# The own rows ahead of the last product group, natural rows last, and two softmax parts joined at the end

## The diff under test

- The stream: the small tiles' own blocks and their degrees now come before the last four product blocks of the fourth group; all six natural blocks come last. The loads of the inside scores come earlier.
- The 128 x 128 inside blocks of the small tiles have a transfer of their own (`sadj`), and GpSimd only masks them.
- TensorE: the own products before the last product group, the third group's scores and the small transposes before the last product, the small chain in the gaps of the dense one; all `keep_busy` matmuls are gone.
- Softmax: the inside exponentials are taken against the inside maximum alone. The outside part keeps its own maximum and sum. Both are scaled to a common maximum at the end by `outw` and the new `share`.
- The small tiles' results are made and stored first, the dense ones last.

```diff
     STREAM = chunk("product", 0, range(GROUPS)) + chunk("own", DG, LARGE)
     STREAM += mixed(chunk("product", 1, range(GROUPS)), degrees_of(0)) + chunk("product", 3, LARGE)
     STREAM += degrees_of(1) + chunk("product", 2, range(DG + 2)) + degrees_of(2)
-    STREAM += chunk("product", 2, range(DG + 2, GROUPS)) + mixed(chunk("product", 3, SMALL), degrees_of(3))
-    NATURAL = [(0, 1), (1, 1), (2, 0), (2, 1), (3, 0), (3, 1)]
-    STREAM += chunk("own", DG, SMALL[:2]) + [("natural", i, h) for i, h in NATURAL[:QT]] + chunk("own", DG, SMALL[2:])
-    STREAM += degrees_of(DG) + [("natural", i, h) for i, h in NATURAL[QT:]]
+    STREAM += chunk("product", 2, range(DG + 2, GROUPS)) + chunk("own", DG, SMALL) + degrees_of(DG)
+    STREAM += mixed(chunk("product", 3, SMALL), degrees_of(3))
+    NATURAL = [(0, 1), (1, 1), (2, 1), (3, 1), (2, 0), (3, 0)]
+    STREAM += [("natural", i, h) for i, h in NATURAL]
-    INSIDE_AT = [STREAM.index(("degree", DG + 1, 2)), STREAM.index(("own", DG, DG + 1))]
+    INSIDE_AT = [STREAM.index(("product", 2, DG)), STREAM.index(("product", 2, DG + 3))]
...
+                            for u in range(QT):
+                                sp.dma_start(sadj[:, u, :], adj_own[QT + u, :, DN + u * P:DN + (u + 1) * P]).then_inc(sadj_loaded, 16)
                         half = slice(INSIDE_AT.index(n) * DN // 2, (INSIDE_AT.index(n) + 1) * DN // 2)
...
+                sp.dma_start(out[QT:2 * QT].rearrange("t p f -> p t f"), fin[:, QT:2 * QT, :]).then_inc(stored, 16)
+                sp.wait_ge(fin_ready, 2 * QT)
                 sp.dma_start(out[0:QT].rearrange("t p f -> p t f"), fin[:, 0:QT, :]).then_inc(stored, 16)
-                sp.wait_ge(fin_ready, 2 * QT)
...
                     power(xmean, rstd, GT * r, GT * (r + 1), var_ready, GT * (r + 1), rstd_ready)
-                power(xmean, rstd, DT - GT, DT, var_ready, DT, rstd_ready)
-                keys_low(0)
-                keys_low(1)
-                power(xmean, rstd, DT, DT + QT, var_ready, DT + QT, rstd_ready)
-                keys_low(2)
-                keys_low(3)
-                mask_own(QT)
+                pool.wait_ge(sadj_loaded, 16 * QT)
+                pool.wait_ge(rstd_ready, DG - 1)
+                for u in range(QT):
+                    block_own(u)
+                pool.wait_ge(sadj_ready, QT)
+                power(xmean, rstd, DT, DT + QT, ovar_ready, QT, own_rstd_ready)
                 pool.wait_ge(sn_hi_ready, 1)
                 nc.gpsimd.tensor_tensor(sn[:, :, F:2 * F], xk[:, DT:DT + QT, :], sn[:, :, 0:F].bitcast(F32),
                                         ALU.subtract).then_inc(sn_lo_ready, 1)
+                keys_low(0)
+                power(xmean, rstd, DT - GT, DT, var_ready, DT, rstd_ready)
+                keys_low(1)
+                keys_low(2)
+                pool.wait_ge(kn_lo_ready, 3)
+                mask_own(QT)
                 mask_own(QT + 1)
+                pool.wait_ge(masked, QT)
+                keys_low(3)
                 for part in range(2):
-                    power(fmean, frstd, QT * part, QT * (part + 1), fvar_ready, QT * (part + 1), frstd_ready)
+                    power(fmean, frstd, QT * (1 - part), QT * (2 - part), fvar_ready, QT * (part + 1), frstd_ready)
...
                     if (r, g) == (2, DG + 2):
                         keys_and_scores(0)
                         keys_and_scores(1)
-                    if (r, g) == (3, DG + 2):
+                    if (r, g) == (3, DG):
+                        for group in SMALL:
+                            own_second(group)
+                    if (r, g) == (3, DG + 1):
                         transpose_keys(2)
+                    if (r, g) == (3, DG + 3):
+                        keys_and_scores(2)
...
-                keys_and_scores(2)
-                own_second(DG)
-                own_second(DG + 1)
-                transpose_keys(DG - 1)
-                keep_busy(O_BANK, tT_hi[:, 0, 0:P], tT_hi[:, 0, :], 20)
-                keys_and_scores(DG - 1)
                 pe.wait_ge(scores, 6)
                 query_constants(CONST_BANK, 0, (kT_hi, kT_lo)).then_inc(const_ps, 1)
-                own_second(DG + 2)
-                own_second(DG + 3)
+                pe.wait_ge(sT_lo_ready, 1)
+                query_products(OWN_BANK, (sT_hi, sT_lo), st_ps)
+                small_scores()
+                transpose_keys(DG - 1)
+                small_probs()
+                keys_and_scores(DG - 1)
+                small_weighted()
                 for i in range(PT):
                     transpose_probs(i)
+                pe.wait_ge(su_lo_ready, 1)
+                values(OWN_BANK, (suT_hi, suT_lo), so_ps)
                 for i in range(2 * DG):
                     weighted_keys(i)
                     if i + PT < 2 * DG:
                         transpose_probs(i + PT)
-                    if i == 3:
...
-                keep_busy(PT_BANK[2], tT_hi[:, 0, 0:P], tT_hi[:, 0, :], 36)
-                small_probs()
-                keep_busy(PT_BANK[2], tT_hi[:, 0, 0:P], tT_hi[:, 0, :], 8)
-                small_weighted()
-                keep_busy(PT_BANK[2], tT_hi[:, 0, 0:P], tT_hi[:, 0, :], 8)
-                pe.wait_ge(su_lo_ready, 1)
-                values(OWN_BANK, (suT_hi, suT_lo), so_ps)
...
+                def outside_weights():
                     act.wait_ge(out_step, 3)
                     nc.scalar.activation(zweight[:], zweight[:], ACT.Exp, scale=2 * NEG).then_inc(out_weights, 1)
-                    act.wait_ge(smax_step, 4)
+                def shares(cols, step, done):
+                    act.wait_ge(step, 3)
+                    nc.scalar.activation(outw[:, cols], dm[:, cols], ACT.Exp)
+                    nc.scalar.activation(share[:, cols], share[:, cols], ACT.Exp).then_inc(done, 1)
+                def small_probs_exp():
+                    act.wait_ge(sbias_ready, 1)
                     for u in range(QT):
                         nc.scalar.activation(sp_[:, u, :], sp_[:, u, :], ACT.Exp, scale=2.0, bias=bias[:, QT + u:QT + u + 1],
                                              accum_out=zs[:, QT + u:QT + u + 1]).then_inc(sprobs, 1)
-                    nc.scalar.activation(outw[:, QT:2 * QT], dm[:, QT:2 * QT], ACT.Exp).then_inc(sout_exp, 1)
...
+                    if item == ("own", DG, DG):
+                        take_sums(2)
                     if item == ("product", 3, DG):
-                        take_sums(2)
-                    if item == ("degree", DG + 2, 3):
                         keys_hi(2)
-                rows_hi(0)
+                    if item == ("degree", DG + 3, 3):
+                        rows_hi(0)
+                hi(sT_hi[:], ps[:, OWN_BANK, :].rearrange("p (k w) -> p k w", k=KT), sT_ps, 1, sT_hi_ready)
+                nc.scalar.copy(sn[:, :, 0:F], xk[:, DT:DT + QT, :]).then_inc(sn_hi_ready, 1)
                 rows_hi(1)
+                queries_hi(OWN_BANK, stT_hi, st_ps, st_hi_ready)
+                rows_hi(2)
+                exp_outside(0)
                 keys_hi(DG - 1)
-                exp_outside(0)
+                small_probs_exp()
                 exp_outside(1)
-                act.wait_ge(max_step, 4)
+                hi(spT_hi[:], ps[:, OWN_BANK, 0:QW], spT_ps, 1, spT_hi_ready)
+                act.wait_ge(bias_ready, 1)
                 for c in range(2):
                     for e in range(QT):
                         exp_inside(c, e)
+                hi(suT_hi[:], ps[:, OWN_BANK, :].rearrange("p (k w) -> p k w", k=KT), su_ps, 1, su_hi_ready)
                 for i in range(2 * DG):
                     if i >= PT:
                         act.wait_ge(pu_done, i - PT + 1)
...
                     if i in (1, 2):
                         for e in range(QT):
                             exp_inside(i + 1, e)
-                    if i == 2:
-                        nc.scalar.activation(outw[:, 0:QT], dm[:, 0:QT], ACT.Exp).then_inc(out_exp, 1)
-                    if i in (3, 4):
-                        rows_hi(i - 1)
-                hi(sT_hi[:], ps[:, OWN_BANK, :].rearrange("p (k w) -> p k w", k=KT), sT_ps, 1, sT_hi_ready)
-                nc.scalar.copy(sn[:, :, 0:F], xk[:, DT:DT + QT, :]).then_inc(sn_hi_ready, 1)
-                exp_outside(QT)
-                queries_hi(OWN_BANK, stT_hi, st_ps, st_hi_ready)
-                exp_outside(QT + 1)
+                    if i == 3:
+                        rows_hi(3)
+                    if i >= PT:
+                        exp_outside(i - PT + QT)
+                outside_weights()
+                shares(slice(QT, 2 * QT), sshift_step, sout_exp)
+                shares(slice(0, QT), shift_step, out_exp)
                 hi(uT_hi[:], ps[:, U_BANK, :].rearrange("p (k w) -> p k w", k=KT), pu_done, 2 * DG, u_hi_ready)
-                exp_outside(QT + 2)
...
-                    stt(top[:, cols], mx[:, cols], 2.0, consts_, ALU.mult, ALU.add).then_inc(step, 1)
+                def softmax_shift(cols, step):
```

(170 more changed lines are left out.)

53 lines of the change are left out of this document (23 added, 30 removed).

## The program it belongs to

```python
def _L0_gnn_ref(input_features, adj, W, b):
    A = (adj != 0).astype(input_features.dtype)
    hidden = input_features @ W + b
    deg = jnp.sum(A, axis=0)
    return A @ hidden / deg[:, None]

def _L1_gnn_ref(x, b, edge_encoding, ptr, Wq, bq, Wk, bk, Wv, bv):
    graph_id = jnp.searchsorted(ptr, jnp.arange(n), side='right') - 1
    mask = graph_id[:, None] == graph_id[None, :]
    query, key, value = x @ Wq.T + bq, x @ Wk.T + bk, x @ Wv.T + bv
    a = jnp.where(mask, query @ key.T * scale, 0.0)
    scores = (a + b + edge_encoding) * jnp.where(mask, 1.0, -1000000.0)
    softmax = jax.nn.softmax(scores, axis=-1) * mask
    return softmax @ value

x = _layernorm(x + _L0_gnn_ref(x, adj, L0_gnn_W, L0_gnn_b))
x = _layernorm(x + _L1_gnn_ref(x, adj, adj, L1_gnn_ptr, ...))
```

## Baseline

| | before |
|---|---|
| time, median of 3 runs | 271.72 us (271.59 to 272.43) |
| profiled execution, span of the slowest core | 265.0 us |
| spans of the 8 cores in it | 256.5 to 265.0 us |
| TensorE matmul busy | 232.7 us, 88% |
| VectorE busy | 163.0 us, 62% |
| ScalarE busy | 146.9 us, 55% |
| GpSimd busy | 53.2 us, 20% |
| moved by DMA | 71.67 MB, mean 270 GB/s |
| chain that ended last | PE 39%, DMA 24%, DVE 21%, ACT 9% |

### Profiler output for the unedited kernel

One profiled execution on the slowest core, in us unless ns is written; L12 is line 12 of the kernel. 1 busy time (PEld: TensorE's weight loads), 2 busy tenths in 40 slices (PEclk: granted clock), 3 DMA queues, 4 the chain that ended last, 5 costly groups with the idle time before them and its releaser, 6 DMA issues.

```text
span 265.0 us, 4601 instructions; the slowest of 8 cores (256.5 to 265.0 us)
## 1 busy us (share of the span) xinstructions
PE 232.7 (88%) x1782; PEld 226.9 (86%) x1782; DVE 163.0 (62%) x287; ACT 146.9 (55%) x375; POOL 53.2 (20%) x58
## 2 busy tenths in 40 slices
PE   7399999999999999999399999988793996779980
PEld 7498999999999999999399998988793996679970
DVE  2359797335541671334448896577575965998754
ACT  2347628914996572498876458252621679258410
POOL 1039999100000000000003300003014300660011
PEclk9779999999979999999979999999998899999797
DMA  5999999999999979999999998999699559930001
GB/s 115 287 335 291 272 314 334 333 341 352 314 315 324 339 244 331 315 335 338 346 346 341 319 343 324 331 329 331 247 295 294 184 141 249 333 142 1 2 28 61
DMA packets 14878, 71.67 MB, mean 270 GB/s; under 512 B 1922, under 2 KB 5250, under 8 KB 7810
## 3 DMA queue, kind: packets, MB, share of 16 engines
q1 hardware_dynamic: 14850, 71.31, 82.5%
HBM read 70.78 MB, written 0.52 MB: 269 GB/s over the span
## 4 chain that ended last, share of the span: by engine, by line
PE 39%; DMA 24%; DVE 21%; ACT 9%; POOL 3%; issue 2%; SPq 1%; DVEq 0%; POOLq 0%; ACTq 0%
PE ps L638 19%; DMA raw<-in_adj_t 16%; PE ps L582 10%; ACT counted_edges L962 6%; DMA raw<-in_adj_own 5%; PE ps L654 3%; DVE least L1193 3%; DMA raw<-in_x_t 2%; DVE xk L1210 2%; PE ps L589 2%; DVE at L1132 2%; DVE xk L1230 2%; DVE raw L1181 2%; DVE xT_lo L1124 2%; DVE xstats L1213 2%
## 5 line engine op out<-in xcount | busy, mean ns | idle before, releaser
L638 PE MATMUL ps<-hid,at 128*128 128x256 f32 x1024 | 126.0, 285 | 7.9 <-DVE at L1132 7.7
L638 PEld LDWEIGHTS ps<-hid,at 128*128 128x128 f32 x1024 | 124.7, 194 | 8.9 <-issue 4.7
L1132 DVE TENSOR_SCALAR at<-raw 128x2048 fp32r<-128x2048 f32 x32 | 40.9, 1277 | 41.8 <-DMA raw<-in_adj_t 32.6
L962 ACT ACTIVATE counted_edges<-raw 128x512 uint8<-128x512 f32 x66 | 40.8, 620 | 28.4 <-DVE raw L1181 28.0
L962 ACT ACTIVATE counted_edges<-at 128x512 uint8<-128x512 f32 x72 | 44.6, 621 | 19.9 <-DVE at L1132 19.1
L524 POOL TENSOR_TENSOR rstd<-xmean,consts 128x4 f32<-128x4 f32 (+1 forms) x5 | 3.7, 733 | 161.3 <-DVE xmean L1216 161.3
L487 POOL TENSOR_TENSOR hid<-hsum,hid 128x512 fp32r<-128x512 f32 x16 | 29.6, 1886 | 16.0 <-ACT hid L930 16.0
L1181 DVE TENSOR_SCALAR raw<-raw 128x2048 f32<-128x2048 f32 (+1 forms) x17 | 20.3, 1192 | 12.6 <-DMA raw<-in_adj_t 12.4
L654 PE MATMUL ps<-hid,own_at 128*128 128x256 f32 x128 | 18.8, 313 | 4.2 <-DVE own_at L1176 4.2
L654 PEld LDWEIGHTS ps<-hid,own_at 128*128 128x128 f32 x128 | 18.2, 220 | 4.4 <-DVE own_at L1176 4.4
L582 PE MATMUL ps<-w_hi,xT_hi 128*128 128x256 f32 x64 | 14.5, 310 | 4.8 <-DVE xT_lo L1124 4.7
(11 more groups left out here) (178 smaller groups left out, 304.5 us busy)
## 6 DMA issues: line engine op xcount, KB each, us to landing
raw<-in_adj_t SPq DMA_DIRECT2D x49, 1024.0 KB, 10.4
raw<-in_adj_own SPq DMA_DIRECT2D x6, 1024.0 KB, 12.6
raw<-in_x_t SPq DMA_DIRECT2D x8, 512.0 KB, 10.2
raw<-in_adj_t SPq DMA_DIRECT2D x6, 512.0 KB, 8.7
xk<-in_x SPq DMA_DIRECT2D x4, 512.0 KB, 6.6
sc<-in_adj_own SPq DMA_DIRECT2D x4, 512.0 KB, 9.9
out<-y SPq DMA_DIRECT2D x2, 256.0 KB, 2.7
w_in<-in_W SPq DMA_DIRECT2D x1, 256.0 KB, 3.1
```

Of the source, the lines that this page charges most:

```text
L638: last = nc.tensor.matmul(ps[:, bank + t // 2, (t % 2) * F:(t % 2 + 1) * F], at[:, k % AT, q, t * P:(t + 1) * P], hid[:, GT * g + q, half ...
L962: last = nc.scalar.activation(counted_edges[:, q, :], edges[:, q, :], ACT.Copy, accum_out=degp[:, GT * g + q, r:r + 1])
L1132: ts(at[:, k % AT], raw[:, n % RAW], 0.0, None, ALU.not_equal).then_inc(at_ready, 1)
```

## Forecast, written ahead of the run

Loads were taken to set the pace up to the last layer-0 product; 17.5 us paid for 5.8 MB moved ahead against 19 us won behind it gave a span of 263.5 instead of 265 and a time of 270.2 us, range 264.5 to 275.5.

## Timing with the edit

Slower: a run takes 5.4% more time than it did.

| | before | after |
|---|---|---|
| time, median | 271.65 us (269.69 to 272.43, 4 runs) | 285.63 us (285.0 to 286.11, 4 runs) |
| ratio, 95% interval | | 1.0537 (1.0492 to 1.0583) |
| span of the profiled execution's slowest core | 265.0 us | 283.9 us |
| median span of the 8 cores | 262.6 us | 281.1 us |
| last product block taken up by VectorE, median of the 8 cores | 188.2 us | 219.8 us |

The change made the kernel 14 us slower, where 1.5 us faster was forecast. (The spans differ by 18.9 us and the times by 14.0. By that the profile of before, 265.0 us, is of an execution of about 266.8 us, nearly 5 us under the median of 271.65, while the one of after, 283.9 us, belongs to 285.67 us.

A forecast was written before the change was run, and what follows sets the result against it.

The forecast's parts named there:

- 5.8 MB ahead at 330 GB/s are 17.5 us: Own groups, degrees and half the inside scores load before the last four products; last product ends near 212 us, not 194.4.
- a row of 315 to 346 GB/s: Load rate from 99 to 185 us in the profile before, where loads set the pace up to the last layer-0 product.
- The part behind the last product shrinks by 19 us: From the last product to the end: 19 us won against 17.5 us paid; span ends at 263.5 instead of 265.
- Its own last terms: After weighted keys at 251 us: split and values 0.6, 0.7, 2.8, VectorE work 1.5 to 3; last results near 256.5.
- The weighted keys last 17 us because ScalarE's exponentials stand between the splits: Weighted keys, 234 to 251 us: four inside exponentials, a row copy and three 2.2 us outside exponentials between eight splits.
- Fillers, the rest of the small chain, and one split and one values product at the end: Behind the weighted keys, 4.74 us of fillers and the small chain's rest go; one split and one values product stay.
- The small VectorE work in the way of uT's split: Near the end, behind the weighted keys: small VectorE work delays the split by 1.5 to 3 us.
- The strongest way to the other side: Without fillers TensorE drops to 1.2 GHz over scores and weighted keys; 4 to 5 us more, 275.5 us; slower overall 0.32.

## Review

### Why the prediction was wrong

**The main cause.** The time is set by when VectorE can take up the last product block (the take-up), and the change moves that from 188.2 to 219.8 us (medians of the eight cores in the two profiles), while the work behind it, the tail, shrinks only from 74.7 to 60.4 us. 31.6 us were paid and 14.3 won. The time went from 271.65 to 285.63 us, ratio 1.0537, which is 3.3 us less than these two numbers give, in the main because the profile of the kernel before is of an unusually short execution. With the transfers of the own blocks and their degrees cut to a few bytes, and everything else as changed, the take-up came 10.7 us earlier, the tail stayed at 60.4 us, and the ratio was 1.0215. With the own blocks behind the last product again (natural blocks still last, softmax still joined, two faults of that order taken out) the take-up was 190.2 us and the ratio 1.0166. So some two thirds of the loss, 3.7 of 5.4 points, come with the blocks placed ahead.

**"5.8 MB ahead at 330 GB/s are 17.5 us": this is the step that failed.** The prediction put the end of the last product near 212 us; it was 229 us. A product block (r, g) is that of row group r and column group g. Between the take-ups of the blocks (2,6) and (3,4), where all of it is inserted, the kernel needs 34.0 us instead of 6.9: 27.1 us for 5.8 MB. The 1.5 MB of inside rows, bias and x cost 7.4 us. The seven own and degree blocks, one of 1 MB and six of 0.5, cost 19.7 us for 4.2 MB, or 213 GB/s. A block is not paid by its bytes. It takes one of four slots, and the load four places behind waits until it has been used. Blocks of 0.5 MB leave half as much under way: from 183.7 to 190 us the DMA engines of the slowest core were 64.5% busy at 133 GB/s, as the own blocks had landed in all four slots and the next load was issued only at 183.67 us, when ScalarE had counted the first of them. Behind the gap, from 190 to 197 us, the engines were fully busy, yet at 219 GB/s. Loaded whole, with 3.1 MB more, the same seven blocks needed only 2.5 us more, at 328 GB/s from 180 to 200 us. With almost no bytes the seven still cost 10.1 of the 19.7 us, since the next real block could not be asked for earlier. The prediction had a row of 315 to 346 GB/s, taken of 1 MB blocks, and used it for blocks of another size and for a passage through the slots that it put at nothing.

The low rate behind the gap was not explained. Packets of 4 KB run there, but smaller ones, of 1 KB, almost alone from 180 to 183.7 us, moved 241 GB/s with the engines 73.5% busy, which makes 328 of a full share, as much as whole blocks. And between 183 and 190 us packets of mostly 4 KB ran at 150 GB/s on one core and at 314 on another, with engines equally busy (0.96). What the smaller blocks, the gap and the packets cost each was not separated.

The Trainium skill, in "DMA: Bandwidth & Descriptors", section "Bandwidth", has loads of 1 MB at 341 GB/s and of 64 KB at 138, measured on loads that GpSimd issues; in this case SyncE issues them. Its whole blocks, at 328 GB/s, come near the first figure; its half ones, of 0.5 MB, make 328 GB/s of a full share in one stretch, while 219 were moved on fully busy engines in another, so no run here shows a rate that goes with the size alone.

**A further 4.5 us were not foreseen.** 1.8 us arise between the products (3,4) and (3,7), and 2.7 us before (2,6), where hardly anything was changed. The changed kernel and the six others of this study, those with the own blocks behind included, show 162.6 to 164.6 us at (2,6) against 161.4 in the one profile of the kernel before. That profile is of an execution nearly 5 us shorter than the median, so these 2.7 us probably belong to it and not to the change; no second profile shows it.

**"The part behind the last product shrinks by 19 us": the direction was right, the size was 15.7 us between the two slowest cores.** The prediction gave 49.9 us from the take-up (189.1 us before, plus 17.5) to the last results at 256.5 us, and 53.2 were measured (223.7 to 276.9). Its own last terms, 251 plus 0.6, 0.7, 2.8 and 1.5 to 3, add up to 256.6 to 258.1 us, not 256.5, a slip of up to 1.6 us. It put the first weighted keys 27.4 us behind the take-up; it was 33.2. There the last group's normalisation took 5.46 us instead of 1.4 beside GpSimd's low parts of keys, and the last scores 5.47 us instead of some 2.8 at a granted clock of 0.50, that is 1.2 GHz, from 240 to 250 us. Neither alone is worth much. With GpSimd's work put later the normalisation took 1.38 us, yet the tail fell by 1.3 us only, since 24 small score matmuls, in which the clock fell (4.34 us instead of 2.83), ended only 1.5 us sooner than the normalisation had. With fillers put back the scores took 2.76 us, and the fillers, begun at the low clock, ate the gain: the tail was 61.3 us against 60.4.

**"The weighted keys last 17 us because ScalarE's exponentials stand between the splits."** They lasted 13.8 us (256.85 to 270.6), against 19.3 before. The exponentials do stand there, and ScalarE is busy for all ten microseconds from 260 to 270 us. But two of the four inside exponentials that it placed between the splits ran before the first weighted keys (255.4 to 256.9 us), which is 1.5 of the 3.2 us. The rest was not traced.

**"Fillers, the rest of the small chain, and one split and one values product at the end."** This held: behind the weighted keys the last results start after 6.3 us, where the kernel before needed 16.5, and the prediction 5.6 to 7.1. The small VectorE work in the way of uT's split cost 2.1 us (weighted keys done at 270.6, 0.6 for the high part, the split at 273.3), within the 1.5 to 3 allowed.

**The strongest way to the other side** was named as idle TensorE at 1.2 GHz, with 275.5 us. The clock did fall over the last scores, though not over the weighted keys (0.99 and 1.00 granted from 250 to 270 us), and the 2.7 us that the scores lost are a small part. The way by which the time really ended 10 us beyond that bound, a dearer passage of the moved blocks, was not among the rivals.

**Natural blocks last.** The prediction has no price for this. With natural blocks last and the softmax joined, but the own blocks behind and the engines in the order of the kernel before, the ratio was 1.0166 (1.01 to 1.0231): six halves of rows bring 13.7 us of minima on VectorE and 12.0 us of exponentials on ScalarE, and late in that kernel four minima (9.0 us), one close behind the other, stood ahead of the small softmax. Other orders of the engines' work were not tried, and in the changed kernel the engines go in another order, so this is the price of that arrangement and not a lower bound.

### What to carry to other kernels

Where blocks pass through a ring of slots, price a moved block by a passage, the next load's wait for its slot included, and not by its bytes: here seven blocks, six of them half ones, cost 19.7 us, seven whole ones 22.2, and seven of a few bytes 10.1. Before work is moved ahead of the last input of the longest chain, compare what it delays (everything behind that input) with what it spares, and look for rows of just those transfers, by size and packet, in the trace before. Where two waits end close together on the way to the same step, here 1.5 us apart, taking out the later one gives no more than that distance.

### What the runs showed of the hardware that was not expected

- VectorE's tensor_scalar from SBUF to SBUF (128 x 256, float32) is held up by a GpSimd tensor_tensor: four of them took 1.38 us with GpSimd at rest and 5.46 us beside two GpSimd instructions of 4.73 us together; in the kernel with the own blocks behind 5.20 us, and 1.38 us once GpSimd waited. "SBUF — State Buffer" of the Trainium skill, section "Who interferes with whom", says that the two share a port pair, that tensor_scalar can take it in its two-port modes, and that the loser waits for the whole instruction; the trace agrees, as GpSimd began first (234.03 against 234.09 us) and the pause of 2.35 us within the four is the length of one GpSimd instruction (2.4 us).
- Fillers can cost what they give back. Put behind 24 small matmuls that already ran at the low level (5.06 us), 28 fillers took 5.91 us; 0.50 of the clock was granted until 242 us and 1.00 from 243, and the scores behind took 2.76 instead of 5.47 us. In the kernel before the clock had fallen as well (0.50 from 204 to 207 us), but there matmuls of the own products and transposes ran meanwhile, and the 20 fillers behind them took 2.64 us at 1.00 from 208 us.
- DMA engines can read almost 100% busy at very different rates in one kernel: on the slowest core of the changed kernel 336 GB/s with packets of 1 and 8 KB (share 0.96), and 219 GB/s with packets of 4 and 8 KB (1.03). The busy share alone doesn't tell that a stretch is at its limit, and small packets alone don't tell that it is slow.
